# Stacks of q and k loaded as six transfers of 8 KB runs instead of twelve of 2 KB

**Profile.** How to read it: one execution, slowest core, us unless ns; L and a number is a source line. 1 busy time by engine, 2 the same in 40 slices (tenths; PEclk the granted TensorE clock), 3 DMA queues, 4 the chain that set the end, 5 groups by cost and what they waited for, 6 DMA issues and landing times.

```text
span 2049.6 us, 36362 instructions
## 1 busy us (share of the span) xinstructions
PE 1897.2 (93%) x12320; PEld 927.4 (45%) x12320; DVE 1424.7 (70%) x4350; ACT 854.3 (42%) x996; POOL 371.0 (18%) x366
## 2 busy tenths in 40 slices
PE   5699999998999989999899989999899999999898
PEld 3243555335553445435454344543445435553444
DVE  4785598755987559874798557976589765987244
ACT  1356422662236622465225642256331663226621
POOL 4211220231211211112211122011220221201100
PEclk9599999999999999999999999999999999999999
DMA  5620521205302143023232040320503205302000
GB/s 156 118 32 2 93 61 34 43 17 78 83 12 43 40 56 83 23 32 67 44 72 49 2 87 23 79 43 3 94 32 62 44 2 92 63 12 43 2 0 21
DMA packets 69824, 99.53 MB, mean 49 GB/s; under 512 B 13328, under 2 KB 32528, under 8 KB 69648
## 3 DMA queue, kind: packets, MB, share of 16 engines
q1 hardware_dynamic: 69648, 97.16, 24.6%
HBM read 62.79 MB, written 33.55 MB: 47 GB/s over the span
## 4 chain that ended last, share of the span: by engine, by line
PE 72%; issue 9%; DVE 8%; DMA 4%; ACT 3%; SPq 2%; POOL 1%; DVEq 0%; POOLq 0%; ACTq 0%
PE psum L475 17%; PE psum L524 11%; PE psum L571 11%; PE psum L546 9%; PE psum L464 5%; PE psum L429 5%; PE psum L491 5%; PE psum L382 3%; DMA k_st<-scratch 3%; ACT region L759 2%; PE psum L673 2%; PE psum L406 2%; DVE mx L1022 2%; SPq L325 2%; DVE mx L1018 2%
## 5 line engine op out<-in xcount | busy, mean ns | idle before, releaser
L759 ACT ACTIVATE region<-psum 128x1024 f32<-128x1024 f32 x576 | 560.8, 1024 | 337.7 <-PE psum L546 335.1
L1022 DVE TENSOR_REDUCE mx<-psum 128x1 f32<-128x512 f32 (+2 forms) x1120 | 578.9, 526 | 138.5 <-PE psum L524 127.6
L475 PE MATMUL psum<-region,w 128*128 128x512 f16 x2048 | 519.8, 378 | 0.0
L524 PE MATMUL psum<-k_st,q_st 96*128 96x512 bf16 (+3 forms) x1536 | 449.7, 338 | 58.1 <-DMA k_st<-scratch 33.7
L752 ACT ACTIVATE region<-psum 128x512 f16<-128x512 f32 x256 | 153.1, 598 | 557.0 <-PE psum L475 445.2
L546 PE MATMUL psum<-q_st,k_st 99*128 99x512 bf16 (+3 forms) x1536 | 321.9, 329 | 16.3 <-DMA q_st<-m_parts 8.2
L571 PE MATMUL psum<-region,v_all 128*32 128x256 f32 (+3 forms) x4096 | 335.2, 419 | 0.0
L864 POOL TENSOR_SCALAR_AFFINE_SELECT region<-region 128x512 f32<-128x512 f32 x256 | 168.4, 677 | 831.5 <-ACT region L759 831.5
L524 PEld LDWEIGHTS psum<-k_st,q_st 96*128 96x128 bf16 x1536 | 138.3, 98 | 344.6 <-issue 74.2
L475 PEld LDWEIGHTS psum<-region,w 128*128 128x128 f16 x2048 | 195.1, 97 | 213.4
L1026 DVE CUSTOM_DVE_ANT_0 dump<-psum,tri_sb 128x128 bf16<-128x128 f32 x896 | 235.5, 281 | 0.0
(11 more groups left out here) (80 smaller groups left out, 1330.0 us busy)
## 6 DMA issues: line engine op xcount, KB each, us to landing
scratch<-parts SPq DMA_DIRECT2D x32, 768.0 KB, 4.0
q_st<-scratch SPq DMA_DIRECT2D x192, 128.0 KB, 5.3
k_st<-scratch SPq DMA_DIRECT2D x192, 128.0 KB, 7.6
x_in<-in_x SPq DMA_DIRECT2D x8, 1024.0 KB, 9.9
out<-y SPq DMA_DIRECT2D x16, 512.0 KB, 3.0
q_st<-m_parts SPq DMA_DIRECT2D x96, 8.0 KB, 1.9
region<-in_k SPq DMA_DIRECT2D x1, 1024.0 KB, 10.0
cos_sb<-in_cos SPq DMA_DIRECT2D x1, 512.0 KB, 5.5
```

What stands on the lines that cost most here:

```text
L475: mm = pe.matmul(psum[:, q, :], w1[:, c, o * P:(o + 1) * P], a[:, c, :], start=(c == 0 and i == 0), stop=(c == 7 and i == 1), skip_group_c ...
L524: mm = pe.matmul(psum[:, mx_bank(b, e), col:col + end - a], q_st[0:KR, buf, j, t * P:(t + 1) * P], k_st[0:KR, buf, j, a:end], start=True, ...
L759: act.activation(probs[:, U % RING, 2 * h:2 * h + 2, :], psum[:, 2 * h:2 * h + 2, :], ACT.Exp, scale=SCALE).then_inc(exp_done, 1)
L1022: op = dve.tensor_reduce(mx[:, g % 2, j, t, a // BANK:a // BANK + 1], psum[:, bank, col:col + wide], AX.X, ALU.max)
```

**Old kernel.**

- time, median of 3 runs: 2056.56 us (2055.34 to 2060.22)
- span of the profiled execution: 2049.6 us
- TensorE matmul (PE) busy: 1897.2 us (93%)
- VectorE (DVE) busy: 1424.7 us (70%)
- ScalarE (ACT) busy: 854.3 us (42%)
- chain that ended last: PE: 72%
- chain: DMA k_st<-scratch: 3%
- chain: issue of the stacks (SPq L325): 2%
- q_st<-scratch, each of 192 transfers of 128 KB: 5.3 us to landing
- k_st<-scratch, each of 192 transfers of 128 KB: 7.6 us to landing

**Reference program.**

```python
q = _rope(heads(x @ wq)); k = _rope(heads(x @ wk)); v = heads(x @ wv)   # [head, batch, s, 16]
# _rope turns features 2i and 2i+1 of a head against each other
scores = einsum('hbqd,hbkd->hbqk', q, k) * 16 ** -0.5                   # causal
o = softmax(scores) @ v
x = layernorm(x + o @ wo)
h = concat([x, -x]); h = s0 * h @ sign(k0); h = relu(h) * 2
h = s1 * h @ sign(k1); h = relu(h) * 2; h = s2 * h @ sign(k2)
out = layernorm(x + h)
```

**Change tried.** The host permutes the columns of wq and wk, so that within each group of four heads the projected rows come as feature 0 of the four heads, feature 1 of the four heads, and so on. In the HBM buffer the four heads' rows of one feature then lie side by side, 4 x 2 KB = 8 KB, and fill one partition of the stack. The order of the six blocks of parts is also changed, so that q is loaded as parts 0 1 2, then 0 1, then 0, and k as part 0 three times, part 1 twice, part 2 once: three transfers of 48, 32 and 16 partitions each. The pairs of the rotation are now four rows apart, and the cos and sin tables follow. The bytes stay the same.

```diff
-Q_PARTS = (0, 1, 2, 0, 1, 0)
-K_PARTS = (0, 0, 0, 1, 1, 2)
-KR = HD * len(Q_PARTS)
+Q_RUNS = ((0, 3, 0), (3, 2, 0), (5, 1, 0))
+K_RUNS = ((0, 3, 0), (3, 2, 1), (5, 1, 2))
+KR = HD * 6
...
-            return b * 384 + 192 * (1 + (g == 3)) if STACK_OF[g] == 0 else b * 192 + 192
+            return b * 192 + 96 * (1 + (g == 3)) if STACK_OF[g] == 0 else b * 96 + 96
...
-                for qk, st, parts_of in ((0, q_st, Q_PARTS), (1, k_st, K_PARTS)):
+                for qk, st, runs in ((0, q_st, Q_RUNS), (1, k_st, K_RUNS)):
...
-                    for r in range(len(Q_PARTS)):
-                        src = scratch[c, qk, parts_of[r], row:row + HG * HD, :].rearrange("(j d) n -> d j n", d=HD)
-                        sp.dma_start(st[r * HD:(r + 1) * HD, buf, :, :], src).then_inc(stacked[buf], 16)
+                    rows = scratch[c, qk, :, row:row + HG * HD, :].rearrange("r (d j) n -> r d (j n)", d=HD)
+                    for r, m, part in runs:
+                        src = rows[part:part + m] if qk == 0 else \
+                            rows[part].unsqueeze(0).to_broadcast([m, HD, HG * S])
+                        sp.dma_start(st[r * HD:(r + m) * HD, buf, :, :].rearrange("p j n -> p (j n)"), src)\
+                            .then_inc(stacked[buf], 16)
...
-            SWAP = [i ^ 1 for i in range(32)]
+            SWAP = [i ^ HG for i in range(32)]
...
-    row = np.arange(P) % HD
+    row = np.arange(P) // HG % HD
...
+    def feature_major(w):
+        w = np.asarray(w)
+        return np.ascontiguousarray(w.reshape(D, G, HG, HD).transpose(0, 1, 3, 2).reshape(D, D))
...
-        "wq": np.ascontiguousarray(L0_attn_wq),
-        "wk": np.ascontiguousarray(L0_attn_wk),
+        "wq": feature_major(L0_attn_wq),
+        "wk": feature_major(L0_attn_wk),
```

**After the run.** The kernel now needs 4.1% more time.

| | before | after |
|---|---|---|
| time, median | 2055.95 us (2051.89 to 2060.22) | 2141.06 us (2136.61 to 2143.12) |
| ratio to before | | 1.041, 95% interval 1.039 to 1.043 |
| span of the profiled execution | 2049.6 us | 2137.8 us |
| TensorE matmul busy | 1897.2 us | 1898.6 us |
| mean granted clock of TensorE | 0.966 | 0.946 |

The change made the kernel 85 us slower. TensorE, VectorE and ScalarE do the same work in nearly the same busy time in all; what grew is TensorE's idle time, from 152.4 us (2049.6 less 1897.2) to 239.2 us (2137.8 less 1898.6).

What follows compares the result with a forecast made beforehand. TensorE, held up by group 3's stack loads, was taken as the bound: 14 us gained from the seven later k_st waits plus 4 to 5 from the first, 18 to 19 us in all, giving 2038 us, range 2023 to 2055.

Steps and rivals of the forecast that it cites:

- What bounds the kernel there: TensorE sets the pace; the stacks hold it up at group 3's first maxima, eight k_st waits, 33.7 us in all.
- The rate of the load: In group 3's stack load, transfers filling 48 and 32 partitions instead of 16 raise 147 GB/s to some 200.
- Issue halves: Issuing a stack's transfers for group 3 falls from 6.8 to about 3.4 us.
- A gain of 3 us per load, 18 to 19 us in all: Group 3's loads land 3 us earlier: 14 us from seven later k_st waits, 4 to 5 from the first sequence's.
- The way named to the slower side: 8 KB runs keep each DMA engine on one partition, about 110 GB/s, loads 3.6 us later, about 2085 us; slower had chance 0.09.

**Why the prediction was wrong.**

Forecast were 2038 us (2023 to 2055) and faster; measured were 2141.06 us. The prediction's steps in turn:

- **What bounds the kernel there: right.** It said that TensorE waits for the stacks in one place per sequence, the first maxima of group 3, and once at the start. All of the loss on k_st sits in those same eight waits: 33.7 us before, 136.6 us after.
- **The rate of the load. Each old transfer fills 16 partitions on all 16 engines, "the new ones fill 48 and 32", so the rate rises to some 200 GB/s: this step failed, and it is the main cause.** It took for granted that all 16 engines go on working. The new transfers list the block of parts (3 or 2) as their outermost dimension, and the transfer was split over that many DMA engines: 3 for the 48 partitions, 2 for the 32. Shown by the packets under 512 B, 4,800 fewer, which is exactly the fall in engines taking part, summed over the transfers (6,144 to 1,344); by the DMA share of 0.13 in the load, two engines of 16, where it was 1.08; and by a load of 26.2 us instead of 12.7 in the fourth sequence, from the first issue to TensorE's next product. With nothing changed but the order of the dimensions in the source, 16 features outermost, the kernel took 2029.15 us instead of 2141.06, and its load of group 3 11.8 us instead of 26.2. With only the transfers of 32 partitions on two engines it took 2078.07 us and that load 18.3 us. By an estimate from the split, the busiest engine carries 528 KB per stack in the change, 320 KB in that kernel and 96 KB with 16 engines throughout; the three load times rise with these bytes, but no run tells the bytes from the mere number of such transfers.
- **Issue halves: nearly right in size.** Expected were 3.4 us for a stack instead of 6.8, measured 3.8. It was worth nothing where the engines themselves are the limit. Where loads follow each other, the queue backed up: in the first sequence the three issues of group 1's q took 8.3 us and those of k 11.7. Further on, the issue of the three small transfers of the maxima, behind the load of group 2 and the next input, took 17.2 us instead of 2.2, and TensorE's wait for them grew by 16.2 us.
- **A gain of 3 us per load, 18 to 19 us in all: too large even with 16 engines at work.** With the feature outermost the fourth sequence's load took 11.8 us instead of 12.7, at 172 to 175 GB/s and not 200; the k_st waits fell by 10.9 us (33.7 to 22.8), not by 18 to 19. The wait at the head of the loop body fell by another 6.6 us (41.7 to 35.1), which the forecast did not have; together that is 17.5 of the 18.9 us between the two profiled spans (2049.6 and 2030.7), and by the medians that kernel was 26 us faster than before (2055.30 to 2029.15). So even there the time, though inside the forecast range, would owe a good part to a wait that the forecast left out.
- **The way named to the slower side was not the one that came.** It was 8 KB runs on single partitions at 110 GB/s, and 2085 us. With twelve transfers of 16 partitions and 8 KB runs, on 16 engines, the kernel took 2071.90 us against 2055.30, and its loads of group 3 moved 135 GB/s on average instead of 143: such an effect is small at most.
- **Missed altogether: a wait that full DMA engines cause elsewhere.** At the jump back to the head of the loop body TensorE stood still for 8.3 us on average, five times, 41.7 us, in the kernel before. With only 2 or 3 engines busy the change removed it, which gave back 41.7 us of the 127.7 by which the waits for k_st, for the maxima and for x grew. The growth for x, 8.6 us, is five new waits of 1.5 to 1.7 us just behind the head, where TensorE now comes early, so some 33 us of the 41.7 were a net gain. Holding the load of group 1 back past the jump, in the kernel before, removed it too and took 2019.00 us against 2059.18, 2.0% less.

That few engines are the cause is shown by the reordered source. That the wait at the jump hangs on the engines being full is shown by the held-back load. That it is TensorE's instructions that come late is read from the trace: in the kernel before, a 16 KB packet of kind "instruction" starts 5.3 us after TensorE has stopped, with all engines full of stack packets, and TensorE goes on 3.5 us after that start; with the load held back the packet starts 2.3 us before TensorE is done with the body, and the wait is 0.84 us. TensorE went on before the last stack packets had landed, so the wait doesn't last until the loads are done. That this queue is TensorE's is inferred from the timing, and when the packet was asked for is not recorded. The Trainium skill, Runtime: NRT & Kernel Launch, section "Instruction fetch mechanics", states that a taken jump to a target outside the fetched pages makes the engine wait for a DMA of them; the traces here agree in place, and in length the wait follows the load on the DMA engines, 0.8 to 8.8 us.

Why the wider transfers are faster at a full share (172 to 175 GB/s against 131 to 137, both with 16 engines and 8 KB runs) stays open: their width isn't separated from their number, six against twelve. The Trainium skill, SBUF — State Buffer, section "Door 1: The DMA port swizzle", states that a DMA's bandwidth depends on how many of 16 ports its partitions reach, 4 for 16 partitions such as 0 to 15 and 8 for 0 to 47; the order of the two rates agrees, and no run here isolates it.

**What to carry to other kernels.**

When transfers are merged, look at the outermost dimension of both sides: a block count of 2 or 3 in front left 14 or 13 of 16 DMA engines idle here, and the profile shows it as a low DMA share beside a wait for that load. Put the dimension of 16 in front, even if it means another order of the rows, as long as both operands of the product share it. And place large loads away from the jump of a loop: idle time put down to "issue" at the head of a loop body while the DMA share is 1 is worth a trial of its own.

**What the runs showed of the hardware.**

- One DMA engine moved 25 GB/s in 8 KB packets when only two worked; with all 16 on the stacks each moved 8 to 11 GB/s at a full share. The DMA share says that an engine is occupied, not that it moves data at its rate.
- 8 KB runs were not faster than 2 KB runs into 16 partitions: over the eight loads of group 3 the mean was 135 GB/s against 143.
- Instructions come through the DMA engines too: a 16 KB packet of kind "instruction" started 5.3 us after TensorE had stopped, while the engines were full of stacks, and 2.3 us before the same point when they were not.
- Long waits cost the clock as well: in the fourth sequence of the kernel after, the granted clock fell to 0.50, which is 1.2 GHz, while TensorE stood still from 923 to 938.9, and the window from 940 to 944, fully busy again, had a mean of 0.71. In the kernel before, the wait of 2.4 us for k_st in the same place left it at 1.00, but the wait of 8.8 us at the head of the loop body took it to 0.50 as well. So the change moved this cost to another place more than it added to it: the products at the head of the body took 121.6 us instead of 132.2 (L429 before, L432 after), and those of scores and of values 328.1 instead of 321.9 and 338.3 instead of 335.2, which is why TensorE's busy time is nearly the same in both.
